# Tile 0's one-hots in the last stream units, its builds between the output products, its evictions ahead of the root

### Which function is being tuned?

```python
# layer 0
e_sum = jax.ops.segment_sum(edge_attr, col, num_segments=N_NODES)
cnt   = jax.ops.segment_sum(ones, col, num_segments=N_NODES)
e_agg = e_sum / jnp.maximum(cnt, 1.0)[:, None]
out   = jnp.concatenate([x, e_agg, u[batch]], axis=1)
x     = _layernorm(x + (jax.nn.relu(out @ W1 + b1) @ W2 + b2))
# layer 1
agg = jax.ops.segment_sum(x[src], dst, num_segments=n)
h   = (1.0 + eps) * x + agg
h   = jax.nn.relu(_bn(h @ W1 + b1, g1, beta1, m1, v1))
h   = _bn(h @ W2 + b2, g2, beta2, m2, v2)
x   = _layernorm(x + h + x)
```

### Which lines change?

On VectorE the low one-hots of tile 0 are made after unit 98 of 0 to 100; both one-hots of tile 1 are made before the last block's residual add, and the low part of the block before the last moves behind the last block's normalization. On TensorE the first two groups of tile 0's build come before the last three output products. On ScalarE all four evictions of tile 0 come before the last block's root. In the tile loop the last part of tile 0's sum comes ahead of tile 1's build, and the first two parts of tile 1's sum come right behind that build, ahead of tile 2's.

```diff
@@ -343,11 +343,11 @@
             if part == 1:
                 last.then_inc(hi_scaled, 1)
 
-        def tile_build(pe, t, tb, also=None):
+        def tile_build(pe, t, tb, also=None, groups=range(GROUPS)):
 
             pe.wait_ge(lo_ready, t + 1)
             pe.wait_ge(hi_scaled, t + 1)
-            for g in range(GROUPS):
+            for g in groups:
                 pe.wait_ge(evacuated, GROUPS * t + g + 1)
                 for k in range(GP):
                     pair = g * GP + k
@@ -787,11 +787,10 @@
             high_part(L0, b - 1)
             for i in range(4):
                 relu(L0, b, i)
-            tile_evacuate(act, 0, 0, range(2))
+            tile_evacuate(act, 0, 0)
             root(L0, b)
             normalize(L0, b, LATE)
             high_part(L0, b)
-            tile_evacuate(act, 0, 0, range(2, GROUPS))
 
             def second_turn(b):
                 act.wait_ge(L1["xT_mm"], b + 1)
@@ -1135,6 +1134,9 @@
                 if u == READY[0]:
                     dve.wait_ge(consts_made, 1)
                 layer0(u)
+                if u == UNITS - 3:
+                    dve.wait_ge(seg_mm, UNITS - 2)
+                    tile_lo(dve, 0, 0)
             b = NBLK - 1
             count_degrees(L0, b)
             row_stats(L0, b - 1)
@@ -1146,8 +1148,9 @@
             step(nc.vector.tensor_reduce(out=misses[:, 3:4], in_=over[:, :], axis=AX.X, op=ALU.add))
             nc.vector.tensor_reduce(out=bad[:, :], in_=misses[:, :], axis=AX.X, op=ALU.add).then_inc(bad_made, 1)
             dve.wait_ge(seg_mm, UNITS)
-            tile_lo(dve, 0, 0)
-            low_part(L0, b - 1)
+            dve.wait_ge(hot16_ready, UNITS)
+            tile_hi(dve, 1, 1)
+            tile_lo(dve, 1, 1)
             dve.wait_ge(L0["slot_ready"], NBLK - 1)
             dve.wait_ge(bad_mm, 1)
             nc.vector.tensor_copy(flags_i[0:1, 0:1], bad_ps[0:1, 0:1]).then_inc(slow_ready, 1)
@@ -1160,10 +1163,8 @@
                 last = nc.vector.tensor_scalar(xn[:, b * BT + t, :], yn[:, b % 2, t, :], rstd[:, t:t + 1],
                                                shifted[:, t:t + 1], ALU.mult, ALU.add)
             last.then_inc(L0["late_normed"], 1)
-            dve.wait_ge(hot16_ready, UNITS)
-            tile_hi(dve, 1, 1)
+            low_part(L0, b - 1)
             low_part(L0, b)
-            tile_lo(dve, 1, 1)
 
             def second_add(b):
                 yb = yn[:, b % 2, :, :]
@@ -1466,8 +1467,9 @@
             nc.tensor.matmul(bad_ps, ones[:, :], bad[:, :], start=True, stop=True).then_inc(bad_mm, 1)
             outs(L0, b, 0, 3, 2)
             outs(L0, b, 3, 4, 4)
+            tile_build(pe, 0, 0, None, range(2))
             outs(L0, b, 4, BT)
-            tile_build(pe, 0, 0)
+            tile_build(pe, 0, 0, None, range(2, GROUPS))
 
             def second_turn(b):
                 if b:
@@ -1510,7 +1512,13 @@
                             tile_sum(pe, 0, 0, part)
                         return
                     if is_number(t, 1):
-                        tile_build(pe, 1, 1, lambda g: tile_sum(pe, 0, 0, 3) if g == 1 else None)
+                        tile_sum(pe, 0, 0, 3)
+                        tile_build(pe, 1, 1)
+                        for part in (1, 2):
+                            tile_sum(pe, 1, 1, part)
+                        return
+                    if is_number(t, 2):
+                        tile_build(pe, 2, 0, lambda g: tile_sum(pe, 1, 1, 3) if g == 1 else None)
                         return
                     if is_number(t, EARLY - 2):
                         spread_slots(L0, NBLK - 1)
```

### Where does the old version spend its time?

One profiled execution on the slowest core, in us unless ns is written; L12 is line 12 of the kernel. 1 busy time (PEld: TensorE's weight loads), 2 busy tenths in 40 slices (PEclk: granted clock), 3 DMA queues, 4 the chain that ended last, 5 costly groups with the idle time before them and its releaser, 6 DMA issues.

```text
span 755.3 us, 24721 instructions
## 1 busy us (share of the span) xinstructions
PE 676.6 (90%) x10278; PEld 566.2 (75%) x10278; DVE 519.4 (69%) x826; ACT 478.3 (63%) x698; POOL 97.6 (13%) x90
## 2 busy tenths in 40 slices
PE   1898998989898998886999999999999999999982
PEld 0566766676776766665899999999999999999761
DVE  5445444453635345369999999999999999997274
ACT  1422345454563536446888888888888888888384
POOL 7220121304040311222000000000000000002500
PEclk9998698999989799998999999999999999999996
DMA  8999999999999999700000000000000000000023
GB/s 288 327 392 339 361 356 372 369 370 385 387 381 345 360 345 379 257 4 12 2 2 0 0 0 0 0 0 0 0 0 0 0 0 0 0 0 2 1 74 100
DMA packets 70489, 117.24 MB, mean 155 GB/s; under 512 B 8707, under 2 KB 15965, under 8 KB 70401
## 3 DMA queue, kind: packets, MB, share of 16 engines
q1 hardware_dynamic: 68849, 114.65, 42.6%
q0 software_dynamic: 1568, 1.61, 0.7%
HBM read 113.03 MB, written 4.03 MB: 155 GB/s over the span
## 4 chain that ended last, share of the span: by engine, by line
PE 79%; DVE 7%; ACT 5%; issue 4%; SPq 2%; DMA 2%; DVEq 0%; ACTq 0%
PE psC L381 35%; PE psB L1293 14%; PE psB L354 11%; PE psC L1308 4%; PE psC L1378 3%; PE psB L1358 3%; PE psB L1296 3%; PE psB L1363 2%; SPq L442 2%; ACT zn L820 2%; ACT xn L724 2%; DVE zn L894 1%; DVE ring L320 1%; DMA ring<-in_edge_attr 1%; DVE stats L1002 1%
## 5 line engine op out<-in xcount | busy, mean ns | idle before, releaser
L381 PE MATMUL psC<-acc 128*128 128x256 f16 x2401 | 295.4, 275 | 4.9 <-ACT acc L366 4.9
L381 PEld LDWEIGHTS psC<-acc 128*128 128x128 f16 x2401 | 227.5, 99 | 35.6 <-ACT acc L366 5.0
L320 DVE TENSOR_TENSOR ring<-zn,lo_iota 128x8192 bf16<-128x8192 bf16 x49 | 216.5, 4418 | 0.0
L366 ACT ACTIVATE acc<-psB 128x784 int32<-128x784 f32 x196 | 154.7, 817 | 48.7 <-PE psB L354 48.6
L342 ACT ACTIVATE index<-index,row_scale 128x1568 bf16<-128x1568 bf16 x98 | 156.5, 1598 | 10.8 <-DVE index L329 10.6
L677 ACT ACTIVATE onehot<-hot 128x512 f32<-128x512 bf16 x101 | 67.7, 671 | 123.2 <-DVE hot L920 123.1
L933 DVE TENSOR_TENSOR acc<-acc,psC 128x140 f32 x101 | 30.4, 301 | 156.2 <-PE psC L1309 152.4
L1293 PE MATMUL psB<-ring,onehot 128*32 128x128 f32 x2592 | 103.5, 308 | 18.0 <-issue 14.9
L354 PE MATMUL psB<-index,ring 128*128 128x49 bf16 x3136 | 107.4, 187 | 2.9 <-DVE ring L320 2.2
L354 PEld LDWEIGHTS psB<-index,ring 128*128 128x128 bf16 x3136 | 104.3, 98 | 7.1 <-DVE ring L320 2.3
L1293 PEld LDWEIGHTS psB<-ring,onehot 128*32 128x32 f32 x2592 | 78.1, 123 | 35.1 <-issue 30.4
(11 more groups left out here) (177 smaller groups left out, 638.3 us busy)
## 6 DMA issues: line engine op xcount, KB each, us to landing
ring<-in_edge_attr SPq DMA_DIRECT2D x324, 256.0 KB
zn<-in_edge_attr SPq DMA_DIRECT2D x80, 256.0 KB
out_rows<-zn SPq DMA_DIRECT2D x6, 448.0 KB
src_pad<-in_src SPq DMA_DIRECT2D x1, 805.5 KB
sources<-src_pad,start_i POOLq DMA_INDIRECT x49
zn<-in_dst SPq DMA_DIRECT2D x1, 768.0 KB
w1a_s<-in_L_gnn_W SPq DMA_DIRECT2D x1, 384.0 KB, 3.4
out_rows<-zn SPq DMA_DIRECT2D x1, 384.0 KB
```

Source lines behind the costliest of these rows:

```text
L320: nc.vector.tensor_tensor(out=lo_hot[:, 1 - tb, :, :, :], in0=tile_of(slot, t)[:, 0:PAIRS].rearrange("p (g q) -> p g q", q=Q).unsqueeze(2) ...
L366: nc.scalar.activation(count_words[:, tb, :, GP * g:GP * (g + 1)].rearrange("p h (a k) -> p h a k", a=2), psB[g % 2][:, :, 0:8 * TILES].re ...
L381: last = nc.tensor.matmul(psC[tb][:, 0:2 * D], counts16[:, tb, h, :], x16[:, h, :, :].rearrange("p a f -> p (a f)"), start=(h == 0), stop= ...
```

### How long did it take before?

| | before |
|---|---|
| median of three executions | 752.96 us |
| profiled execution: time / span | 757.08 / 755.3 us |
| TensorE (PE) busy | 676.6 us, 90% |
| VectorE (DVE) busy | 519.4 us, 69% |
| ScalarE (ACT) busy | 478.3 us, 63% |
| mean granted TensorE clock | 0.955 of full |
| chain of waits: PE / DVE / ACT | 79% / 7% / 5% |

### What was expected?

Short dependent steps between VectorE, ScalarE and TensorE, some 45 us before TensorE runs nearly without a gap, were taken to bound it. +2.9 + 1.0 - 1.5 = +2.4, less 0.4 absorbed: +2.0 on 752.96, so 754.9 us, range 751.0 to 758.5.

### What happened to the run time?

Run time went up by 0.62%.

The changed kernel took 757.75 us (median of 9, 750.95 to 759.14) beside 751.00 for the kernel before (9 executions, 749.00 to 753.91). The ratio is 1.0062, 95% interval 1.0034 to 1.0090, so the change costs 2.6 to 6.8 us, 4.7 in the middle. A ratio is estimated from executions at most 1.5% above their kernel's fastest, and it is not the quotient of the medians, which is 1.0090 here.

The account below looks back on a forecast made before the run.

Parts of the forecast that it names:

- The late adds: End of the stream: a 4.42 us build on VectorE makes the last adds and the last block's chain about 2.9 us later.
- The builds between the output products: Last three output products: 32 build products of 1.02 us go ahead, so the second residual add comes 1.0 us later.
- The gains: First tiles of the second layer: -1.5 us from evictions moved to idle ScalarE time, and 0.4 us more absorbed in waits.
- early evictions of tile 0: ScalarE, between tile 1's high part and scaling: two late evictions, 1.52 us, move to idle time, -1.5 us.
- absorbed waits: TensorE's waits around tile 2's one-hots, 2.24 us before: estimated to absorb 0.4 us more of the delay.
- tile 2's one-hots: VectorE, first tiles: come about when they did, 4 us of delay eaten by 4.4 + 1.8 us taken off VectorE.
- The strongest way to the other side: Tile 0's sums, starting some 4 us early, keep TensorE's clock up and delays vanish in VectorE's gain: about 751 us.

### Why was the prediction right on the side and short in size?

It said 754.9 us, 751.0 to 758.5, most likely within 1%: two microseconds of loss. The measured median is 757.75, the ratio 1.0062 (1.0034 to 1.0090), a loss of some 4.7 us. The side and the range held; the forecast ratio of 1.0026 lies below the interval. That the number came so near was partly luck: two costs that the forecast put at nothing, 1.68 and 3.20 us, were nearly half made up by gains more than twice as large as forecast (4.11 us against 1.9).

The main cause is tile 0's low one-hots, made by VectorE ahead of the stream's last two adds. With this part alone the traced stretch from VectorE's last mask operation in the stream to tile 4's build, behind which all traces are alike, grew by 4.38 us, and with the whole change by 4.37 (52.38 to 56.75). The other parts cancel in the traces, 0.94 - 4.11 + 3.20 = 0.03, which is chance and not design; the largest cost among them is TensorE's new order of the first tiles. One trace of each kernel stands behind these figures.

- **The late adds.** Predicted: the stream's last adds and all behind them come 2.9 us later, as the build of 4.42 us starts where the masks end. Measured: TensorE's count products, its first work on the last adds, start 6.50 us behind the start of the last mask instead of 3.84, +2.66. Right.
- **The clock.** The step that failed by omission: the prediction put no price on what TensorE's longer wait does to TensorE. It waited 3.72 us instead of 1.07 for the last add, its granted clock went from 1.00 to 0.50, and the stretch from the count products to the first output product took 11.11 us instead of 9.43: +1.68. With 32 matmuls that nobody reads put into that wait, and the adds as late as ever, the clock stayed at 1.00 and the stretch was 9.43. The Trainium skill, "TensorE: Matmul & The Clock Gate", section "What's actually happening", says that the clock is gated by how busy TensorE has been recently; the traces agree, with 0.50 behind the bare wait and 1.00 behind the filled one.
- **The builds between the output products.** Predicted: the last block's second residual add comes 1.0 us later. Measured: from the first output product to ScalarE's root 7.05 us instead of 6.11, +0.94. Right.
- **The gains.** Predicted: -1.5 from the early evictions of tile 0 and -0.4 of absorbed waits, -1.9. Measured behind the root: -1.18 up to tile 3's build and +0.27 from there to tile 4's, -0.91. The size was off because two large terms stand behind it. With TensorE's old order of the first tiles put back into the changed kernel, the stretch from the root to tile 3's build took 21.70 us instead of 25.81, so the early one-hots of tile 1 and the early evictions are worth -4.11 together (no run parts the two); the new order costs 3.20 of that (24.63 + 7.46 against 21.70 + 7.19). The prediction priced the new order at nothing. It was right that VectorE finishes tile 2's one-hots about when it did (36.95 us behind the last mask operation's start, 36.00 before), but TensorE comes to that tile's build only after 43.29 us instead of 36.10. In the new order the sums of tile 1 stand ahead of tile 2's build: TensorE waits 3.80 us for the last eviction of tile 1, ScalarE waits 6.17 us for something of tile 2 to evict, and TensorE then waits 1.83 us for the scaling of tile 3.
- **The strongest way to the other side.** It said that TensorE, busy with tile 0's sums, keeps its clock and swallows the delays, 751 us. Half came true: the first 32 sums of tile 0 took 3.77 us at full clock instead of 6.00. Then the clock fell in the 3.80 us wait, and the first 32 sums of tile 1 took 5.61.

The sum of what was measured: 2.66 + 1.68 + 0.94 - 4.11 + 3.20 = 4.37 us. The timed runs are coarser than these terms. They show that the whole change loses (1.0062) and the one-hots alone lose (1.0032, 1.0001 to 1.0063). That the matmuls in the wait regain 1.68 us and the old order 3.20 is shown by one trace each; timed, these two kernels stand at 1.0055 (1.0029 to 1.0080) and 1.0019 (0.9975 to 1.0064) to the kernel before, and neither is told apart from the changed kernel. The change with VectorE's program of the kernel before, so with tile 0's low one-hots back behind the stream and tile 1's late again, stood at 1.0055 (1.0024 to 1.0087): taking tile 0's one-hots out of the stream is not enough while the new order stays and tile 1's come late. No run had both repairs, the one-hots behind the stream and the old order, beside tile 1's early one-hots.

### What carries over to other kernels?

Work put into an engine's queue ahead of a handoff delays everything behind that handoff by its length less the slack there, however idle the engine looked on average: 4.42 us of one-hots came out as 2.66 us of delay and, in a run with half of them there, 2.28 us as 0.52, the same slack of 1.76 us both times. A wait given to TensorE has two prices, its length and the clock behind it, and in this chain of short matmuls the second was 63% of the first (1.68 to 2.66). Where whole-kernel times scatter by more than the effect, cut the traces at events on both sides of the change and compare the stretches: stretches with the same program and clock agreed here to some hundredths of a microsecond (9.43 us from the count products to the first output product in four kernels, 11.11 in three), while one with the same program and another course of the clock differed by 0.57 us (24.63 and 24.06 from the root to tile 3's build).

### What did the hardware show unexpectedly?

- With half of tile 0's low one-hots in the stream TensorE waited 1.59 us for the last add, and the clock was at 0.50 right behind that wait; in the kernel before it stayed at 1.00 behind 1.07 us, with the same small matmuls ahead of both. The length of a wait does not settle it: ahead of tile 3's build both the changed kernel and the one with its new order but without its VectorE part waited 1.83 us, with the same matmuls ahead at 1.00, and the clock behind was 1.00 in the one and 0.54 in the other.
- Two waits filled with matmuls that nobody reads (32 and 14 of them, 3.66 and 1.69 us) kept the clock at full, and the stretch from the count products to the first output product took 9.43 us both times. The Trainium skill, "Perfetto Trace Analysis", section "Matmul Optimizations", advises to let matmuls execute back to back in batches, as the engine scales its power with its use; the two filled waits agree with that as far as the clock goes, and the timed runs do not show the gain over the whole kernel.
- Most of the scatter of the traced executions came from the stream: the start of the stream's last mask operation lay between 319.50 and 327.00 us, while the last 378 us, from tile 4's build on, repeated to 0.1 us across eight kernels.
